# Far-value sets summed on VectorE, queries padded by DMA, and two key jobs moved ahead of the query jobs

**Trace summary.** One profiled execution on the slowest core, in us unless ns is written; L12 is line 12 of the kernel. 1 busy time (PEld: TensorE's weight loads), 2 busy tenths in 40 slices (PEclk: granted clock), 3 DMA queues, 4 the chain that ended last, 5 costly groups with the idle time before them and its releaser, 6 DMA issues.

```text
span 684.4 us, 17804 instructions; the slowest of 8 cores (680.7 to 684.4 us)
## 1 busy us (share of the span) xinstructions
PE 642.6 (94%) x5692; PEld 449.3 (66%) x5692; DVE 525.2 (77%) x868; ACT 376.1 (55%) x873; POOL 347.4 (51%) x477
## 2 busy tenths in 40 slices
PE   1999799999999999999999999999999999999784
PEld 1685376767767677776757676776766676675342
DVE  4314778787788989989786878777787989978875
ACT  2345256657474655656574755656574655646444
POOL 4000635546246986858591322525256785898600
PEclk9999999999999999999999999999999999999795
DMA  8999711424525243442546343432437143221313
GB/s 185 170 164 202 132 32 39 135 77 80 123 49 153 57 132 63 94 116 40 155 64 155 61 127 64 108 109 58 137 55 155 33 116 103 48 78 33 93 35 135
DMA packets 110504, 67.82 MB, mean 99 GB/s; under 512 B 97679, under 2 KB 97807, under 8 KB 110416
## 3 DMA queue, kind: packets, MB, share of 16 engines
q1 hardware_dynamic: 104688, 57.71, 35.0%
q0 software_dynamic: 5728, 8.98, 8.7%
HBM read 35.29 MB, written 16.78 MB: 76 GB/s over the span
## 4 chain that ended last, share of the span: by engine, by line
PE 73%; DVE 9%; DMA 6%; issue 5%; ACT 4%; POOL 3%; DVEq 0%; ACTq 0%; SPq 0%; POOLq 0%
PE p_job L875 28%; PE p_job L965 14%; PE p_job L891 13%; PE p_sc L906 6%; PE p_o L926 4%; DMA s_wqkv<-wqkv 3%; PE p_o L956 3%; DMA s_oT<-s_obuf 2%; POOL s_tmp L379 2%; PE p_job L1000 2%; DVE s_pm L453 2%; DVE s_obuf L463 2%; PE p_job L983 2%; ACT s_hid L714 1%; PE p_job L991 1%
## 5 line engine op out<-in xcount | busy, mean ns | idle before, releaser
L379 POOL TENSOR_TENSOR s_tmp<-s_vaug,s_sct 128x264 bf16<-128x264 bf16 x248 | 164.9, 698 | 175.1 <-PE p_o L956 173.2
L875 PE MATMUL p_job<-s_xT,s_wqkv 128*128 128x256 bf16 x2048 | 242.6, 272 | 2.2 <-DMA s_wqkv<-wqkv 1.0
L453 DVE TENSOR_TENSOR s_pm<-s_pm,s_mask 128x512 bf16<-128x512 bf16 (+1 forms) x256 | 150.5, 591 | 89.5 <-ACT s_pm L691 86.9
L875 PEld LDWEIGHTS p_job<-s_xT,s_wqkv 128*128 128x128 bf16 x2048 | 194.5, 98 | 27.4 <-issue 3.7
L691 ACT ACTIVATE s_pm<-p_sc 128x512 bf16<-128x512 f32 (+1 forms) x256 | 147.9, 581 | 62.8 <-PE p_o L926 48.3
L359 POOL TENSOR_TENSOR s_x<-s_x,s_bpb 128x256 f32<-128x256 f32 x128 | 103.1, 839 | 120.1 <-DVE s_bpb L558 66.7
L965 PE MATMUL p_job<-s_wproj,s_oT 128*128 128x512 bf16 x496 | 119.5, 385 | 3.4 <-DMA s_oT<-s_obuf 3.4
L891 PE MATMUL p_job<-s_wqkv,s_xT 128*128 128x512 bf16 x512 | 120.7, 379 | 0.0
L906 PE MATMUL p_sc<-s_qZ,s_kT 128*128 128x256 bf16 x496 | 97.1, 276 | 0.2 <-ACT s_pm L691 0.2
L664 ACT ACTIVATE s_qT<-p_job,s_col 128x256 bf16<-128x256 f32 x128 | 53.7, 470 | 68.6 <-PE p_job L875 66.6
L926 PE MATMUL p_o<-s_vaug,s_pm 128*128 128x66 bf16 x992 | 71.9, 194 | 9.2 <-DVE s_obuf L463 4.7
(11 more groups left out here) (90 smaller groups left out, 541.4 us busy)
## 6 DMA issues: line engine op xcount, KB each, us to landing
s_x<-x SPq DMA_DIRECT2D x32, 512.0 KB, 4.3
y<-s_x SPq DMA_DIRECT2D x31, 512.0 KB, 3.5
s_wqkv<-wqkv POOLq DMA_DIRECT2D x3, 2048.0 KB, 34.5
s_wproj<-wproj POOLq DMA_DIRECT2D x1, 2048.0 KB, 64.1
s_xT<-s_xn SPq DMA_TRANSPOSE x59, 3.1
s_bpb<-bproj SPq DMA_DIRECT2D x1, 512.0 KB, 15.2
y<-s_x SPq DMA_DIRECT2D x2, 256.0 KB, 2.1
s_oT<-s_obuf SPq DMA_TRANSPOSE x31, 3.1
```

What stands on the lines that cost most here:

```text
L379: pool.tensor_mul(far_set(t, j, w0, 4 * SLOT), vaug[:, v0 + w0:v0 + w0 + 4 * SLOT], view(sct, (t % TPC) * 48 + j * 16 + 4 * g, (1, 4), (0, ...
L453: dve.tensor_tensor(pm[:, p0:p0 + w], pm[:, p0:p0 + w], mask[:, 0:w], OP.min).then_inc(m_mask)
L875: t = pe.matmul(b[:, k * CH:(k + 1) * CH], wqkv[:, w:w + 128], xT[:, x0:x0 + CH], start=(k == 0 and d == 0), stop=(k == 1 and d == NDC - 1))
```

**Old kernel.**

| | us |
|---|---|
| median of 3 runs | 685.96 |
| lowest and highest | 685.9 and 686.98 |
| the profiled execution's own time | 686.28 |
| its span, slowest core | 684.4 |
| TensorE matmul busy | 642.6 (94%) |
| VectorE busy | 525.2 (77%) |
| ScalarE busy | 376.1 (55%) |
| GpSimd busy | 347.4 (51%) |

**Task.**

```python
def fenwick_mask(T):
    m = np.zeros((T, T), dtype=bool)
    for i in range(T):
        j = i + 1
        while j <= T:
            m[i, j - 1] = True
            j += j & -j
        step = 1
        while i - step >= 0:
            m[i, i - step] = True
            step *= 2
    ...
# attention
qkv = layernorm(x) @ W_qkv + b_qkv
attn = where(mask, q @ k.T * Dh ** -0.5, -inf)
x = x + softmax(attn) @ v @ W_proj + b_proj
# feed-forward: 64 scalars, each with 16 hidden units
s = layernorm(x) @ Win + bin_
h = relu(s[..., None] * W1 + b1)
x = x + (einsum('btmh,mh->btm', h, W2) + b2) @ Wout + bout
```

**Modification.** Tiles other than the last three of a core: the far sets beyond the first are added to the first on VectorE (far_sum, one or two additions of 1056 elements, at steps 4 and 7, and 14 and 15), GpSimd adds none, and TensorE's far_add brings one set to the output. From the second chunk on, qZ is filled by two DMAs for each tile, issued on the sync engine's queue, in place of two VectorE copies. Two key jobs stand at steps 0 and 1, the four query jobs at 2, 3, 4 and 7, and the other two key jobs at 8 and 9. The far products of a chunk's first tile go from steps 4, 5 and 6 to 8, 9 and 10, and the statistics of the first layer norm from steps 7 and 10 to 6 and 11. The diff without the edits of the job order, of ScalarE's copies and of the wait counts that follow from it:

```diff
-FARV = [sum(len(far_of(u)) + (len(far_of(u)) == 3) for u in range(t)) for t in range(NTL + 1)]
+FARD = [sum(max(0, len(far_of(u)) - 1) for u in range(min(t, NTL - 3))) for t in range(NTL + 1)]
+FARV = [sum(len(far_of(u)) + (len(far_of(u)) == 3 and u >= NTL - 3) for u in range(t)) for t in range(NTL + 1)]
...
+            def pad_q(c, i):
+
+                z0 = i * NDC * 256
+                sp.wait_ge(m_qe, 8 * c + 8)
+                sp.wait_ge(m_sc, 8 * (TPC * (c - 1) + i + 1))
+                for k in range(2):
+                    p = slice(64 * k, 64 * k + 64)
+                    dst = qZ[p, z0:z0 + NDC * 256].rearrange("p (d z q) -> p d z q", d=NDC, z=2)[:, :, k, :]
+                    src = qT[p, :].rearrange("p (d i q) -> p d i q", d=NDC, i=TPC)[:, :, i, :]
+                    sp.dma_start(dst, src).then_inc(m_qz[i], 16)
...
                 o_t(TPC * n)
+                pad_q(n + 1, 0)
                 if ahead:
                     for i in range(TPC):
                         x1_t(n + 2, i)
+                pad_q(n + 1, 1)
...
-                if len(offs) == 3:
+                if len(offs) == 3 and t >= NTL - 3:
                     for g in range(4):
...
+            def far_sum(t, j):
+
+                if j > FARD[t + 1] - FARD[t]:
+                    return
+                dve.wait_ge(m_fv, 4 * (FARV[t] + j + 1))
+                if j > 1:
+                    dve.wait_ge(m_fd, FARD[t] + j - 1)
+                dve.tensor_tensor(far_set(t, 0, 0, VA_W), far_set(t, 0, 0, VA_W), far_set(t, j, 0, VA_W),
+                                  OP.add).then_inc(m_fd)
...
-                    if s in (4, 5, 6) and nxt:
-                        far_qk(TPC * (n + 1), s - 4)
+                    if s in (4, 7):
+                        far_sum(TPC * n, 1 + s // 7)
                     if s in (5, 6) and prev:
                         resid1(TPC * n - 1, s - 5)
                     if s == 8 and prev:
                         ln2_norm(TPC * n - 1)
+                    if s == 8:
+                        far_qk(TPC * (n + 1), 0)
+                    if s in (9, 10):
+                        far_qk(TPC * (n + 1), s - 8)
...
-                    if n and s in (7, 10) and ahead:
-                        ln1_stats(n + 2, (7, 10).index(s))
+                    if n and s in (6, 11) and ahead:
+                        ln1_stats(n + 2, (6, 11).index(s))
...
-                    if s == 11 and nxt:
-                        pad_q(TPC * (n + 1))
+                    if s == 11:
                         far_qk(TPC * (n + 1) + 1, 0)
...
-                    if s == 15 and nxt:
-                        pad_q(TPC * (n + 1) + 1)
+                    if s in (14, 15):
+                        far_sum(TPC * n + 1, s - 13)
...
             def scores(s):
                 t, hp = s // 8, s % 8
                 if hp == 0:
-                    pe.wait_ge(m_pad, t + 1)
+                    if t < TPC:
+                        pe.wait_ge(m_pad, t + 1)
+                    else:
+                        pe.wait_ge(m_qz[t % TPC], 32 * (t // TPC))
...
             def far_add(t):
-                n = min(2, len(far_of(t)))
+                n = min(2 if t >= NTL - 3 else 1, len(far_of(t)))
                 if not n:
                     return
                 pe.wait_ge(m_fv, 4 * FARV[t + 1])
+                if FARD[t + 1]:
+                    pe.wait_ge(m_fd, FARD[t + 1])
...
                     if s == 0:
                         if nxt and n:
-                            q(n + 1, 0)
+                            k(n + 1, 0)
...
```

More of the change, by code:

```diff
@@ L71, in pool_jobs @@
         a, b, z = n + 1, n - 1, n - 2
-        order = [("Q", a, 0), ("WO", z, 0), ("WO", z, 1), ("Q", a, 1), ("Q", a, 2), ("WO", z, 2), ("Q", a, 3),
-                 ("WO", z, 3), ("K", a, 0), ("PJ", b, 2), ("PJ", b, 3), ("K", a, 1), ("K", a, 2), ("K", a, 3),
+        order = [("K", a, 0), ("WO", z, 0), ("WO", z, 1), ("K", a, 1), ("Q", a, 0), ("WO", z, 2), ("Q", a, 1),
+                 ("WO", z, 3), ("Q", a, 2), ("PJ", b, 2), ("PJ", b, 3), ("Q", a, 3), ("K", a, 2), ("K", a, 3),
                  ("V", a, 0), ("V", a, 1), ("V", a, 2), ("WI", b, 0), ("PJ", n, 0),
@@ L191, in build_program @@
         m_ke, m_pad, m_e = sem("k_copied"), sem("q_padded"), sem("far_qk")
+        m_qz = [sem(f"q_padded_in{i}") for i in range(TPC)]
+        m_fd = sem("far_sets_added")
         m_mask, m_rc, m_on = sem("masked"), sem("o_recip"), sem("o_norm")
@@ L419, in ln1_norm, with pad_first @@
                                   rs1[:, i:i + 1], OP.subtract, OP.mult).then_inc(m_n1)
-            def pad_q(t):
-                c, i = t // TPC, t % TPC
+            def pad_first(i):
                 z0 = i * NDC * 256
-                dve.wait_ge(m_qe, 8 * c + 8)
-                if t >= TPC:
-                    dve.wait_ge(m_sc, 8 * (t - 1))
+                dve.wait_ge(m_qe, 8)
                 for k in range(2):
@@ L515, in _ @@
             dve.tensor_copy(view(xT2, 0, (128, NDC), (1, 128)), view(col, BV, (1, NDC), (0, 128))).then_inc(m_bvt)
-            pad_q(0)
-            pad_q(1)
+            pad_first(0)
+            pad_first(1)
             dve.wait_ge(m_mk, 16)
@@ L559, in _ @@
                                               bpb[:, g * 512:(g + 1) * 512], OP.add).then_inc(m_bpd)
-                    if s == 11 and nxt:
-                        pad_q(TPC * (n + 1))
+                    if s == 11:
                         far_qk(TPC * (n + 1) + 1, 0)
-                    if s == 12 and nxt:
+                    if s == 12:
                         far_qk(TPC * (n + 1) + 1, 1)
@@ L658, in q_copy @@
                 if j == 0 and c:
-                    act.wait_ge(m_pad, TPC * c)
+                    act.wait_ge(m_pad, TPC)
+                    if c > 1:
+                        for i in range(TPC):
+                            act.wait_ge(m_qz[i], 32 * (c - 1))
                     if FARS[TPC * c]:
@@ L699, in far_exp @@
                 if FARV[t - 1]:
-                    act.wait_ge(m_fv, 4 * FARV[t - 1])
+                    act.wait_ge(m_fv, 4 * (FARV[t - 2] + len(far_of(t - 2))))
                 act.activation(sct[:, i * 48:i * 48 + w], po[:, 1024 + FAR0 + i * 48:1024 + FAR0 + i * 48 + w],
@@ L759, in _ @@
                         ln1_rstd(2)
-                    if s in (0, 1, 2, 3) and nxt and n:
-                        q_copy(n + 1, s)
+                    if s in (0, 1) and nxt and n:
+                        k_copy(n + 1, s)
+                    if s in (2, 3) and nxt and n:
+                        q_copy(n + 1, s - 2)
                     if s == 7 and prev:
                         ln2_rstd(TPC * n - 1)
-                    if s in (4, 7, 8, 9) and nxt and n:
-                        k_copy(n + 1, (4, 7, 8, 9).index(s))
+                    if s in (4, 7) and nxt and n:
+                        q_copy(n + 1, 2 + (s == 7))
+                    if s in (8, 9) and nxt and n:
+                        k_copy(n + 1, s - 6)
                     if s == 10 and nxt and n:
@@ L769, in _ @@
                         far_exp(TPC * (n + 1))
-                        if ahead and n:
-                            ln1_rstd(n + 2)
                         if n:
@@ L774, in _ @@
                     if s == 12:
+                        if ahead and n:
+                            ln1_rstd(n + 2)
                         if nxt and n:
@@ L778, in _ @@
                             s_copy(n - 1)
-                    if s == 14 and nxt:
+                    if s == 14:
                         far_exp(TPC * (n + 1) + 1)
@@ L1039, in _ @@
                         if nxt and n:
-                            q(n + 1, 1)
+                            k(n + 1, 1)
                     if s in (2, 3):
                         if nxt and n:
-                            q(n + 1, s)
+                            q(n + 1, s - 2)
                         if prev2:
@@ L1064, in _ @@
                         far_add(TPC * n)
-                    if s in (4, 7, 8, 9) and nxt and n:
-                        k(n + 1, (4, 7, 8, 9).index(s))
+                    if s in (4, 7) and nxt and n:
+                        q(n + 1, 2 + (s == 7))
+                    if s in (8, 9) and nxt and n:
+                        k(n + 1, s - 6)
                     if s == 10:
```

**Predicted.** TensorE was taken to set the time, its steps following with hardly a gap. From 685.96 us, less 9.5 saved on far sets, plus 3.5 waiting for the third product, came 680 us, between 674.5 and 686.5.

**After the run.** Change in run time: +1.4%.

| | before | after |
|---|---|---|
| median, us | 686.98 | 696.44 |
| range of the comparable runs, us | 685.9 to 688.55 | 692.64 to 699.93 |
| ratio | | 1.014, 95% interval 1.0116 to 1.0164 |
| profiled execution, us | 686.28 | 699.93 |
| spans of the 8 cores, us | 680.7 to 684.4 | 684.5 to 698.4 |

What follows compares the result with a forecast made beforehand.

Steps and rivals of the forecast that it cites:

- The step that failed: the normalization: Output normalization on VectorE, ended at 306.07 us just ahead of its user; its delay by the second product added no term.
- the strongest way to a slower kernel: Both products, 1.79 us, delay the normalization and fall on TensorE in 8 chunks: 690.8 us; chance of slower 0.12.
- The wait for the third product: Between step 10's mask and step 11's far scores: TensorE waits up to 0.84 us in each of 8 chunks, 6.7 us.
- the discount: Steps 4 to 6 are relieved, so the mask should come earlier: half the 6.7 us wait counted, 3.5 us.
- The saving of 9.5 us: On TensorE, 21 tiles each lose one far set of three matmuls at 0.45 us: 9.5 us saved.
- The sums and the pads: VectorE gains 34 sums, 30 us, and loses 62 query copies, 38 us; nobody was expected to wait for DMA pads.

**Why the prediction was wrong.**

I forecast 680 us, a gain of 6, and the kernel became 1.4% slower (696.44 against 686.98 us).

**Main cause.** The far products of the next chunk's first tile now stand on VectorE between the masks, just ahead of the output normalization and of the far scores, at the moment when GpSimd starts its far values. VectorE's products then take 1.1 instead of 0.69 us and its masks 0.84 instead of 0.42 us. From the slowest core before to the slowest after, TensorE's wait for the normalization rises from 4.7 to 12.5 us, and a new wait of 4.8 us for a product appears; behind the gaps the granted clock falls from 2.4 to 1.2 GHz (half clock), for 20.5 us in all. Three runs show it: with the products cut to an eighth in the same places the kernel took 683.12 us (686.44 before, in the same series), with GpSimd merely held back until the products are done 686.66 us (687.79 before), and neither had half clock between 100 and 630 us; with all of the change but the sums it took 695.33 us (687.79 before). The keys-first job order was not tried by itself, but it stands in all three, and with the products cut no loss is left.

**The step that failed: the normalization.** The forecast's sum has one new wait, for the third product, and puts the delay of the output normalization by the products ahead of it at nothing. In the chunk I looked at, the normalization ended at 306.07 us and the matmuls behind it began at 306.42, so it had 0.35 us to spare against two products of 0.69 to 1.1 us each. I wrote that two products might fall on TensorE, at 690.8 us, but kept it as the strongest way to a slower kernel instead of a term. It was the likely case, and I counted it in 8 chunks; two products stand ahead of the normalization in 12, and on the slowest core TensorE waited in all 12, 0.56 to 1.30 us each. In the fifth chunk it came in time on three cores and 1.3 us late on five, by whether VectorE or GpSimd went first.

**Two terms were missing.** One is the stretching: I priced the product by its mean of 0.893 us, which mixes 0.69 us alone and 1.1 us beside GpSimd, and did not ask what GpSimd does at steps 8 to 10. The other is the clock. TensorE had been at full clock from 100 to 630 us on every core, and on the slowest core two gaps of 1.30 and 0.71 us within two microseconds ended that; a stretch of 3.4 us at half clock cost a chunk about 1.7 us (41.7 against 40.03 us). The Trainium skill, "TensorE: Matmul & The Clock Gate", section "HAM oscillation — how this bites in real kernels", describes a kernel in which waits for DMA send the clock down again and again. The trace agrees that waits do it, with 0.50 granted from 273 to 279 us, but the gaps here are shorter than the DMA waits of that kernel.

**The wait for the third product** was seen and placed rightly. It stands between the mask of step 10 and the far scores, and I counted up to 0.84 us in 8 chunks, 6.7 us; measured were 4.8 us in 7 waits. Here the discount failed: I halved it to 3.5 us, because VectorE's steps 4 to 6 are relieved and the mask should come earlier. But the mask of step 10 stands behind the normalization, and two products had just been put ahead of that.

**The saving of 9.5 us** (21 sets less on TensorE at 0.45 us) was counted rightly as work: 63 matmuls went. As time it was too large. With the sums alone the kernel gained 4.1 us (683.71 against 687.79). The rest is spread: the third chunk even took 39.5 instead of 38.7 us, the last one 1 to 2 us more, and TensorE's waits for masks and normalization did not shrink (5.8 and 5.1 us against 4.3 and 4.7). What makes those two chunks longer is open.

**The sums and the pads** were harmless, as forecast. The 34 sums took 25.8 us (0.76 us each; I had estimated 30), and TensorE waited for no DMA pad; with the pads put back on VectorE the kernel took 702.18 us.

**The order alone does not settle it.** With all three products behind the normalization and the far scores a step later, the kernel took 689.94 us: the normalization's wait fell to 1.5 us and the far scores' rose to 10.6.

**The saving itself made the collision worse.** The sums and the moves together cost 6 us more than the two apart (+9.5 against -4.1 and +7.5). With two sets left in far_add, it ends 0.45 us later and GpSimd, which waits for it, starts when VectorE's first product is through; in the fifth chunk TensorE then waits 0.25 us for the normalization on every core. With one set GpSimd starts within 0.1 us of that product, and the wait is 1.30 us on five cores of eight. Neither part alone has half clock between 100 and 629 us. How the 6 us divide between this and the clock is open.

**What to carry to other kernels.**

Before an operation is moved on an engine with slack, look at what stands right behind it in its new place, how late that already is for its user, and which engine starts beside it: an average load of 77% tells nothing of these. Price an operation by its row alone and its row beside GpSimd, not by the mean. Ask what a saving starts earlier: a shorter far_add released GpSimd just when VectorE came to the products. New waiting on TensorE can cost more than twice its length when the clock goes down with it (gaps of 0.57 and 0.71 us in the fourth chunk, and 1.7 us more at half clock).

**What the runs showed of the hardware.**

Beside GpSimd three VectorE operations of different sizes were all 0.42 us longer than alone: a product of 128 columns 0.64 against 0.22 us, a mask of 512 columns 0.84 against 0.42, a product of 1024 columns 1.11 against 0.69. That fits a wait for GpSimd's running multiplication, whatever one's own size. In the other direction a GpSimd multiplication of 0.62 us lasted 2.18 us while three VectorE operations passed. The normalization, which reads PSUM, took 1.36 us with or without GpSimd.

The clock fell after gaps of 1.30 and 0.71 us with work between them. In the fourth chunk gaps of 0.57 and 0.71 us came on all eight cores; it fell on three of them and not on the other five. The runs of such a kernel spread more: 692.64 to 699.93 us after, 685.9 to 688.55 before; that the clock is the reason is likely but not shown.

The pads (60 DMAs from SBUF to SBUF, 31,680 more packets on the queues) raised the share of the hardware queue from 35.0 to 40.2%, and the transposes on the same queue still landed in 3.1 us.
